# A three-stage decoder layer on eight cores: the projection stage reordered, and the output weight's scale moved into the attention stage

## The chip, the cores and the metric

The kernel runs on the eight NeuronCores of one Trainium2 chip. Each core has TensorE (PE), VectorE (DVE), ScalarE (ACT), GpSimd (POOL) and SyncE (SP, which issues most DMAs here). The metric is the device time of the slowest core in microseconds. The eight cores do not talk to each other: core 2b and core 2b+1 each take half of the 512 query tokens of batch b, own tokens first, and both compute the keys and values of all 512.

## The reference

For each batch: x plus a quantised self-attention, then plus a cross-attention over 64 context rows, then plus a routed low-rank expert. The change is in the first part alone:

```python
def _act_quant(x):                       # per token
    scale = QB / jnp.clip(jnp.max(jnp.abs(x), axis=-1, keepdims=True), 1e-05, None)
    q = jnp.clip(jnp.round(x * scale), -QB - 1, QB) / scale
def _weight_quant(w):                    # one scale for a whole matrix
    scale = 1.0 / jnp.clip(jnp.mean(jnp.abs(w)), 1e-05, None)
    q = jnp.clip(jnp.round(w * scale), -1.0, 1.0) / scale
def _bitlinear(x, w):
    return jnp.einsum('...i,oi->...o', _act_quant(x), _weight_quant(w))
normed = _layernorm(hidden_states, ln_w, ln_b)     # hidden_states is itself a layernorm of x
q, k, v = _bitlinear(normed, Wq), _bitlinear(normed, Wk), _bitlinear(normed, Wv)
q, k = _rope(q), _rope(k)
attn = softmax(q @ k.T / sqrt(32)); out = attn @ v          # 32 query heads, 8 key/value heads
return _bitlinear(out, Wo)
```

So no matrix can be quantised before the mean of its absolute values is known, and no token before its largest value is. Wq and Wo are 1024 x 1024, Wk and Wv 256 x 1024.

## The kernel before, in words

Every engine has one written stream of instructions; what orders them across engines is semaphores. Nothing is scheduled by a program, so the order in the source is the order of issue. There are three stages, `project`, `attend` and `finish`, with a barrier of all engines between them.

**project** (lines 141 to 648). x comes as four tiles of 128 tokens. DVE takes each tile's statistics and two chains of small instructions for the norm factors (`ln_factors`, two tiles each); ACT normalises, POOL multiplies by the norm weight (L437), DVE adds the norm bias (L535), takes the largest value (L536), ACT scales and rounds by adding and dropping a large constant (MAGIC), DVE makes 16-bit integers (L545), PE transposes them (L283) and ACT lays them out. The norm weight and bias come as 512 KB broadcasts each. Meanwhile the weights: ACT sums absolute values (L374, L391), PE adds over partitions (L276), DVE makes the scale (L525). For Wk and Wo a first guess of the mean sets a rounding grid (`spacing`, `round_row` L521) on which the exact sums are taken. A weight is then scaled plus MAGIC (POOL L440, ACT L349 or DVE L621), clipped (DVE L529), and MAGIC taken off into 16 bits (POOL L445, DVE L627). 32 products give keys and values of four token tiles (L306); 32 more give the queries, as eight chunks of Wq become ready (L322). DVE, POOL and ACT apply the rotary turn and split keys and queries into high and low 16-bit halves. The eight rows of Wo are rounded (`round_wo`, DVE) and summed (`sum_wo`, ACT L382) in between, and their total (`TOTAL_O`) must be there before the stage ends.

**attend** (687 to 1136). Per pair of query heads, 16 pairs by 4 key chunks are 64 steps. PE makes scores for a row maximum (L836) which DVE reduces (L1048, 64 of them and 8 up front before the first exponential), scores again with the maximum in (L864), ACT takes exponentials (L972, 64), POOL or DVE makes their low halves (L1029, L1052), PE weighs values. Beside that weights are streamed in pieces of 512 KB: first Wo (`woT`, 8 pieces, scaled by ACT L982, clipped by DVE L1072, laid by POOL L1036), then half of the cross-attention's Wq (4) and the expert's `ra` (2), which ACT and DVE split (L977, L1066).

**finish** (1149 on) is the cross-attention, the expert and the output. The change only renames places there.

## Time and profile before

| what | us |
|---|---|
| three runs | 298.62, 298.87, 309.93 |
| median | 298.87 |
| the profiled execution, its own time | 296.99 |
| its span, slowest core (core 1) | 295.1 |
| spans of the eight cores | 291.0 to 295.1 |
| DVE busy in the span | 232.2 (79%) |
| PE, ACT, POOL busy | 211.1, 164.5, 133.8 |
| last work of DVE in project | ends at 92.35 |
| first exponential of attend | starts at 103.22 |

The profiled execution's own time contains 1.9 us around the span. All times of rows are from the span's start, on core 1. `project` takes the first 92 us, `attend` from there to about 207, `finish` the rest. A row's "idle before" is time in which that engine had nothing it could start; what follows the arrow is whose event ended it.

### The profile page before, as it was taken

The page shows a single profiled execution, that of the slowest core. Times are in us where ns is not written, and L with a number is a line of the kernel's source. Part 1 is how long each engine was busy: PE and PEld are TensorE (multiplying, and loading weights), DVE is VectorE, ACT ScalarE, POOL GpSimd, SP SyncE. Part 2 cuts the span into 40 slices and gives each one's busy share as a digit, 9 for nine tenths or more (in the row PEclk, how much of TensorE's full clock was granted, in tenths as well). Part 3 has the DMA queues.
Part 4 walks back from the last instruction along what each step waited for, and adds up shares of the span by engine and source line. Part 5 has one row for each costly group of instructions (what it writes and reads, how often), then busy time and mean ns, then how long its engine had stood idle before and what let it go on. Part 6 is the DMA issues. An engine that isn't in the chain of part 4 may idle for free. (4 is left out here: it accounts for less than half of the span.)

```text
span 295.1 us, 5052 instructions; the slowest of 8 cores (291.0 to 295.1 us)
## 1 busy us (share of the span) xinstructions
PE 211.1 (72%) x1947; PEld 129.0 (44%) x1947; DVE 232.2 (79%) x476; ACT 164.5 (56%) x240; POOL 133.8 (45%) x100
## 2 busy tenths in 40 slices
...
GB/s 135 232 370 279 300 304 320 77 1 2 0 0 6 282 296 62 74 142 74 91 127 74 143 10 1 2 0 2 123 315 343 76 2 2 0 1 2 0 0 144
DMA packets 12664, 32.58 MB, mean 110 GB/s; under 512 B 5216, under 2 KB 5344, under 8 KB 12000
## 3 DMA queue, kind: packets, MB, share of 16 engines
...
HBM read 31.18 MB, written 1.05 MB: 109 GB/s over the span
## 5 line engine op out<-in xcount | busy, mean ns | idle before, releaser
L1029 POOL TENSOR_TENSOR a_lo<-a_pt 128x512 f16<-128x512 f32 x41 | 51.6, 1276 | 23.6 <-ACT a_pt L972 23.5
L972 ACT ACTIVATE a_pt<-a_psS,cst 128x512 f32<-128x512 f32 x64 | 41.8, 682 | 9.9 <-PE a_psS L864 9.6
L1048 DVE TENSOR_REDUCE a_nm<-a_psM 128x1 f16<-128x512 f32 x60 | 39.2, 683 | 4.3 <-PE a_psM L836 4.2
L836 PE MATMUL a_psM<-a_st 96*128 96x512 f16 x60 | 24.2, 414 | 7.3 <-DVE a_nm L1048 7.3
L877 PE MATMUL a_psO<-heads,a_pt 128*128 128x33 f16 x256 | 26.0, 181 | 4.0 <-DVE xt L1060 3.9
L864 PE MATMUL a_psS<-a_st 97*128 97x512 f16 x64 | 25.8, 403 | 3.1 <-ACT a_pt L972 2.0
L1499 POOL TENSOR_SCALAR b_raw<-b_raw 128x1024 f32<-128x1024 f32 x8 | 8.5, 1066 | 38.7 <-ACT Wo L1463 38.7
L877 PEld LDWEIGHTS a_psO<-heads,a_pt 128*128 128x128 bf16 x256 | 22.1, 98 | 8.8 <-DVE a_lo L1052 3.6
L879 PE MATMUL a_psO<-heads,a_lo 128*128 128x33 f16 x256 | 25.6, 179 | 0.0
L878 PE MATMUL a_psO<-heads,a_pt 128*128 128x32 f16 x256 | 25.6, 179 | 0.0
L1052 DVE TENSOR_TENSOR a_lo<-a_pt 128x512 f16<-128x512 f32 x23 | 25.2, 1104 | 0.0
L878 PEld LDWEIGHTS a_psO<-heads,a_pt 128*128 128x128 bf16 x256 | 21.2, 99 | 4.9 <-issue 0.6
L276 PE MATMUL p_psW<-p_wguess,p_ones 128*128 128x1 f32 x4 | 1.1, 355 | 30.5 <-ACT p_junk L374 29.2
L879 PEld LDWEIGHTS a_psO<-heads,a_lo 128*128 128x128 f16 x256 | 20.9, 97 | 0.0
L1282 PE MATMUL b_psQ<-b_zT_hi,wq_hi 128*128 128x256 f16 x64 | 17.5, 273 | 0.0
L1282 PE MATMUL b_psQ<-b_zT_hi,wq_lo 128*128 128x256 f16 x64 | 17.4, 273 | 0.0
L1282 PE MATMUL b_psQ<-b_zT_lo,wq_hi 128*128 128x256 f16 x64 | 17.4, 273 | 0.0
L955 ACT ACTIVATE a_st<-a_psT 96x1024 f16<-96x1024 f16 (+1 forms) x16 | 12.8, 801 | 8.2 <-PE a_psT L827 8.2
L1501 POOL TENSOR_TENSOR heads<-b_raw,Wo 128x1024 f16<-128x1024 f32 x8 | 17.0, 2130 | 0.7
L126 PE MATMUL p_psP<-p_Wt 128*128 128x512 f16 x54 | 14.7, 436 | 1.9 <-DVE p_turn_s L555 1.9
L1282 PE MATMUL b_psW<-Wo,b_oT_hi 128*128 128x512 f16 x32 | 12.1, 378 | 3.6 <-DVE b_oT_lo L1516 2.2
L276 PEld LDWEIGHTS p_psW<-p_wguess,p_ones 128*128 128x128 f32 x4 | 1.0, 311 | 30.7 <-issue 29.1
...
## 6 DMA issues: line engine op xcount, KB each, us to landing
p_raw_q<-wqT SPq DMA_DIRECT2D x8, 512.0 KB, 16.4
...
```

The costliest lines, as they stand in the source:

```text
L126: pe.matmul(bank[:], lhs, rhs, start=True, stop=True)
L836: pe.matmul(bank[:], st[0:96, g % ST_RING, 1 + pr, t * P:(t + 1) * P], st[0:96, g % ST_RING, 0, :], start=True, stop=True).then_inc(m_full, 1)
L864: pe.matmul(psS[step % 2][:], st[0:97, g % ST_RING, 0, c * P:(c + 1) * P], st[0:97, g % ST_RING, 1 + pr, :], start=True, stop=True).then_i ...
L877: pe.matmul(bank[:, t, :], pt_hi[h % 3][:, c, q], Vs[:, c, g, 0:DH + 1], start=(c == 0), stop=False)
L878: pe.matmul(bank[:, t, 0:DH], pt_hi[h % 3][:, c, q], Vs[:, c, g, DH + 1:], start=False, stop=False)
L879: mm = pe.matmul(bank[:, t, :], lo[:, h % 3, c, q], Vs[:, c, g, 0:DH + 1], start=False, stop=(c == NT - 1))
L972: act.activation(pt[:, h % 3, c, :], psS[step % 2][:], ACT.Exp, scale=cst[:, 0:1]).then_inc(s_free, 1)
L1029: ins = pool.tensor_tensor(lo[:, h % 3, c, :], pt[:, h % 3, c, :], pt_hi[h % 3][:, c, :], ALU.subtract)
L1048: dve.tensor_reduce(nm[:, g % 2, t, pr:pr + 1], bank_of(w)[0][:], AX.X, ALU.max, negate=True).then_inc(m_free, 1)
L1052: ins = dve.tensor_tensor(lo[:, h % 3, c, :], pt[:, h % 3, c, :], pt_hi[h % 3][:, c, :], ALU.subtract)
L1282: mm = pe.matmul(bank, l, r, start=(first and i == 0), stop=(last and i == len(terms) - 1))
L1501: pool.tensor_tensor(wout[1][:, k, :], raw[:, k, :], wout[0][:, k, :], ALU.subtract).then_inc(split_lo, 1)
```

## The change

In `project`:

- The norm weight and bias come as two 4 KB tiles [128 x 8]; PE makes rows of them in PSUM, by 16 transposes of broadcast columns. The two 512 KB broadcasts go.
- DVE centres x and multiplies by the weight in one instruction out of PSUM (`weigh_centred`, 4), then by the factor and adds the bias in another (`add_bias`, 4). ACT's `normalise`, POOL's `scale_ln` and one of the two chains go.
- ACT sums Wk, Wv, Wk again on its grid, and Wq by pairs of chunks, ahead of laying out tokens. DVE's two sums of Wq and the sum for Wo's guess go.
- POOL, not ACT, turns tokens into integers (`to_integers`); PE transposes the 32-bit numbers, and ACT takes MAGIC off while laying out. `quantise` (4 on DVE) goes.
- Wq goes by eight units of two chunks by 512 columns, so half of the queries' columns is whole after four. ACT scales five units and limits two, POOL scales three and limits five, DVE clips all and limits one.
- Ten products that nobody reads (`WARM_KEYS`) stand ahead of the keys' and values' products.
- Only the guess of Wo's mean stays. The scales of tokens are folded into `sx_k` and `sx_q`.

In `attend`:

- DVE rounds four rows of Wo ahead of the first maxima (`ROUNDS_EARLY`), and four at steps 0 to 3. ACT sums three before the first exponential (`SUMS_EARLY`) and five at steps 1, 3, 5, 7 and 9. At step 12 the total becomes the scale.
- The streamed pieces come as wq (4), ra (2), woT (8), in STEPS - 4 steps.

The core of the diff:

```diff
-            pool.wait_ge(ln_in, 32)
-            for t in range(NT):
-                scale_ln(t)
-            pool.wait_ge(scaled[WV], 1)
+            pool.wait_ge(raw_v_in, 16)
             divide(WV, raw_v[:])
...
-            limit(WV, 0, raw_v[:], Wt[:, :, KV:2 * KV])
-            limit(WK, 0, raw_k[:], Wt[:, :, 0:KV])
-            for t in range(NT):
-                turn_keys(t)
-            for k in range(KC - 1):
-                limit(WQ, k, raw_q[:, k, :], Wt[:, k, 2 * KV:])
-            keys_low()
+            to_integers(0)
+            to_integers(1)
+            limit(WV, raw_v[:], Wt[:, :, KV:2 * KV])
+            limit(WK, raw_k[:], Wt[:, :, 0:KV])
+            to_integers(2)
+            to_integers(3)
+            pool.wait_ge(scaled[WQ], 1)
+            scale_unit(3)
+            limit_unit(0)
...
+                dve.scalar_tensor_tensor(y[t], xt[:, t, :], mv[:, t, 0:1], lnw_rows, ALU.subtract, ALU.mult)
...
+                ins = dve.scalar_tensor_tensor(y[t], y[t], rs[:, t:t + 1], lnb_rows, ALU.mult, ALU.add)
...
+            largest(0)
+            largest(1)
+            token_scales(0)
             scale_of(WV, TOTAL_V, D * KV)
-            token_scale(2)
-            quantise(1)
+            weigh_centred(2)
+            weigh_centred(3)
             scale_of(WK, TOTAL_K, D * KV)
-            token_scale(3)
+            largest(2)
             dve.wait_ge(rounded[WV], 1)
             clip(WV, raw_v[:])
-            quantise(2)
             dve.wait_ge(rounded[WK], 1)
             clip(WK, raw_k[:])
-            quantise(3)
...
+            largest(3)
+            token_scales(1)
...
+            keep_warm(pe, WARM_KEYS, psX, ones[:].bitcast(F16)[:, 0:P], Wt[:, 0, 0:S])
...
-STREAM = (("woT", KC * D), ("wq", KC * D - LATE), ("ra", KC * (NE + E)))
+STREAM = (("wq", KC * D - LATE), ("ra", KC * (NE + E)), ("woT", KC * D))
+STREAM_STEPS = STEPS - 4
+ROUNDS_EARLY, SUMS_EARLY, SUM_STEPS, TOTAL_AT = 4, 3, (1, 3, 5, 7, 9), 12
...
+            for j in range(ROUNDS_EARLY):
+                round_wo(j)
             for w in range(PER_G):
                 maxima(w)
...
+                if step < ROWS_O - ROUNDS_EARLY:
+                    round_wo(ROUNDS_EARLY + step)
```

The stream of POOL up to the keys' and values' products, before (p_y and p_turn_s hold tokens, p_raw_v and p_raw_k the two weights, p_Wt their 16-bit form):

```order
L437 TENSOR_TENSOR p_y<-p_y,p_lnw 128x1024 [waits p_xhat,p_ln_in]
L437 TENSOR_TENSOR p_y<-p_y,p_lnw 128x1024 [waits p_xhat]
L437 TENSOR_TENSOR p_turn_s<-p_turn_s,p_lnw 128x1024 [waits p_xhat] x2
L440 TENSOR_SCALAR p_raw_v<-p_raw_v,wr 128x2048 [waits p_scaled2]
L440 TENSOR_SCALAR p_raw_k<-p_raw_k,wr 128x2048 [waits p_scaled1,p_raw_k_in]
L445 TENSOR_SCALAR p_Wt<-p_raw_v 128x8x256 [waits p_clipped2]
L445 TENSOR_SCALAR p_Wt<-p_raw_k 128x8x256 [waits p_clipped1]
```

and changed, up to the first unit of Wq:

```order
L467 TENSOR_SCALAR p_raw_v<-p_raw_v,wr 128x2048 [waits p_scaled2,p_raw_v_in]
L467 TENSOR_SCALAR p_raw_k<-p_raw_k,wr 128x2048 [waits p_scaled1,p_raw_k_in]
L463 TENSOR_SCALAR p_y<-p_y,p_sq 128x1024 [waits p_tok_scale] x2
L471 TENSOR_SCALAR p_Wt<-p_raw_v 128x8x256 [waits p_clipped2]
L471 TENSOR_SCALAR p_Wt<-p_raw_k 128x8x256 [waits p_clipped1]
L463 TENSOR_SCALAR p_turn_s<-p_turn_s,p_sq 128x1024 [waits p_tok_scale] x2
L475 TENSOR_SCALAR p_raw_q<-p_raw_q,wr 128x2x512 [waits p_scaled0]
```

The weight's two scalings came behind four multiplications of tokens; now the tokens' four conversions to integers stand behind the scalings, the last two behind both limits.

PE around the keys' and values' products, before (L283 transposes tokens, L306 is the products, L276 the sums over partitions):

```order
L283 MATMUL p_psT<-id,p_qi 128x128 x7
L276 MATMUL p_psW<-p_wguess,p_ones 128x1 [waits p_scaled2,p_guessed_o]
L306 MATMUL p_psP<-p_Wt,p_aT 128x512 [waits p_t_free,p_limited2,p_limited1]
L306 MATMUL p_psP<-p_Wt,p_aT 128x512 x7
L306 MATMUL p_psP<-p_Wt,p_aT 128x512 [waits p_t_free]
L306 MATMUL p_psP<-p_Wt,p_aT 128x512 x7
L306 MATMUL p_psP<-p_Wt,p_aT 128x512 [waits p_t_free]
L306 MATMUL p_psP<-p_Wt,p_aT 128x512 x7
L306 MATMUL p_psP<-p_Wt,p_aT 128x512 [waits p_t_free]
L306 MATMUL p_psP<-p_Wt,p_aT 128x512 x7
L276 MATMUL p_psW<-p_wsum_q,p_ones 128x1 [waits p_summed_q,p_scaled1]
```

and changed (L320 the last half tile's transposes, L127 products that nobody reads, L345 the keys and values, L311 the sum of Wq):

```order
L320 MATMUL p_psT<-id,p_turn_s 128x128 x3
L127 MATMUL p_psX<-p_Wt,ones 128x512 x10
L345 MATMUL p_psA<-p_Wt,p_aT 128x512 [waits p_limited2,p_t_free,p_limited1,p_ln_read]
L345 MATMUL p_psA<-p_Wt,p_aT 128x512 x7
L345 MATMUL p_psA<-p_Wt,p_aT 128x512 [waits p_t_free]
...
L345 MATMUL p_psA<-p_Wt,p_aT 128x512 x7
L311 MATMUL p_psW<-p_wpart,ones 128x1 [waits p_scaled1,p_summed_q]
L311 MATMUL p_psW<-p_wpart,ones 128x1 x3
L127 MATMUL p_psX<-p_Wt 128x512 x8
```

The sum for Wo's guess no longer stands ahead of the products; ten products more do. The total of Wq still stands behind all 32.

DVE at the start of attend, before (a_nm are row maxima, a_lo low halves, L1072 a clip of streamed Wo):

```order
L1043 MEMSET a_st 1x4x512
L1048 TENSOR_REDUCE a_nm<-a_psM 128x1 [waits a_m_full] x2
L1048 TENSOR_REDUCE a_nm<-a_psO 128x1 [waits a_m_full] x2
L1048 TENSOR_REDUCE a_nm<-a_psS 128x1 [waits a_m_full] x2
L1048 TENSOR_REDUCE a_nm<-a_psM 128x1 [waits a_m_full] x4
L1079 TENSOR_SCALAR mb<-a_mk 128x128 [waits a_mask_in]
L1048 TENSOR_REDUCE a_nm<-a_psM 128x1 [waits a_m_full] x9
L1052 TENSOR_TENSOR a_lo<-a_pt 128x512 [waits a_s_free]
L1048 TENSOR_REDUCE a_nm<-a_psM 128x1 [waits a_m_full]
L1072 TENSOR_SCALAR a_raw<-a_raw 128x1024 [waits a_scaled]
```

and changed (L151 rounds a row of Wo, some rows kept where half of the cross-attention's Wq will lie; L1113 is a low half of streamed Wq):

```order
L1090 MEMSET a_st 1x4x512
L151 TENSOR_SCALAR Wo<-Wo,step_o 128x1024 [waits nat_o_in0]
L151 TENSOR_SCALAR Wo<-Wo,step_o 128x1024 [waits nat_o_in1]
L151 TENSOR_SCALAR Wo<-Wo,step_o 128x1024 [waits nat_o_in2]
L151 TENSOR_SCALAR Wo<-Wo,step_o 128x1024 [waits nat_o_in3]
L1095 TENSOR_REDUCE a_nm<-a_psM 128x1 [waits a_m_full] x2
L1095 TENSOR_REDUCE a_nm<-a_psO 128x1 [waits a_m_full] x2
L1095 TENSOR_REDUCE a_nm<-a_psS 128x1 [waits a_m_full] x2
L1095 TENSOR_REDUCE a_nm<-a_psM 128x1 [waits a_m_full] x4
L1132 TENSOR_SCALAR mb<-a_mk 128x128 [waits a_mask_in]
L1095 TENSOR_REDUCE a_nm<-a_psM 128x1 [waits a_m_full] x2
L151 TENSOR_SCALAR wq_late_hi<-wq_late_hi,step_o 128x1024 [waits nat_o_in4]
```

Four roundings stand ahead of all maxima, four more between later ones.

## Rows read from the trace of the kernel before

**Rows 1.** Stretches: PE, PEld, DVE, ACT, POOL busy (count); granted clock; DMA share; GB/s
```profile
104.00:112.00 8.00, 7.05 (x39) 2.98 (x38) 7.06 (x12) 5.04 (x8) 3.12 (x3) 0.81 0.86 310
112.00:120.00 8.00, 6.34 (x62) 3.10 (x59) 6.95 (x11) 7.83 (x12) 4.40 (x4) 0.83 0.19 51
120.00:160.00 40.00, 35.11 (x549) 24.17 (x548) 39.73 (x68) 35.35 (x53) 33.42 (x29) 0.95 0.31 92
```

**Rows 2.** DVE's timeline: start, us, line, operation, tiles, count, idle before it
```profile
17.57 2.09 DVE L505 TENSOR_SCALAR p_va<-p_mv 128x2 f32<-128x2 f32 x1
...
24.65 1.23 DVE L535 TENSOR_TENSOR p_y<-p_y,p_lnb 128x1024 f32<-128x1024 f32 x1
25.91 1.22 DVE L536 TENSOR_REDUCE p_am<-p_y 128x1 f32<-128x1024 f32 x1
...
32.20 1.53 DVE L521 TENSOR_SCALAR p_nat_k<-p_nat_k,p_step_k 128x1024 f32<-128x1024 f32 x2
...
42.15 1.31 DVE L529 TENSOR_SCALAR p_raw_v<-p_raw_v 128x2048 f32<-128x2048 f32 x1
...
43.98 2.92 DVE L529 TENSOR_SCALAR p_raw_k<-p_raw_k 128x2048 f32<-128x2048 f32 x1
```

**Rows 3.** SP's issue of Wk's rows; DMA issues: KB each, us to landing
```profile
5.65 0.67 SPq L257 DMA_DIRECT2D p_nat_k<-wk_nat  x1
...
p_nat_k<-wk_nat SPq DMA_DIRECT2D x1, 1024.0 KB, 14.1
```

**Rows 4.** POOL's timeline in project
```profile
34.71 2.85 POOL L440 TENSOR_SCALAR p_raw_v<-p_raw_v,wr 128x2048 f32<-128x2048 f32 x1 [2.98 <-DVE wr L526]
...
43.55 2.26 POOL L445 TENSOR_SCALAR p_Wt<-p_raw_v 128x2048 f16<-128x2048 f32 x1 [1.17 <-DVE p_raw_v L529]
...
64.45 1.04 POOL L445 TENSOR_SCALAR p_Wt<-p_raw_q 128x1024 f16<-128x1024 f32 x1 [1.98 <-DVE p_raw_q L529]
...
69.61 5.74 POOL L445 TENSOR_SCALAR p_Wt<-p_raw_q 128x1024 f16<-128x1024 f32 x4 [0.63 <-DVE p_raw_q L529]
...
75.32 2.55 POOL L455 TENSOR_TENSOR heads<-p_turn_c,heads 128x1024 f16<-128x1024 f32 x1
```

**Rows 5.** PE's timeline; then L306 alone in two stretches
```profile
50.34 9.77 PE L306 MATMUL p_psP<-p_Wt,p_aT 128*128 128x512 f16 x32
...
50.30:55.85 5.55, 5.50 (x14) 1.97 (x15) 1.00 0.46 177
55.85:60.20 4.35, 4.26 (x20) 1.76 (x18) 1.00 0.03 13
```

**Rows 6.** DVE's timeline, scale of Wq to the end of project
```profile
61.98 0.15 DVE L525 TENSOR_SCALAR wm<-p_psW 128x1 f32<-128x1 f32 x1
...
63.68 0.68 DVE L529 TENSOR_SCALAR p_raw_q<-p_raw_q 128x1024 f32<-128x1024 f32 x1
...
68.12 4.89 DVE L529 TENSOR_SCALAR p_raw_q<-p_raw_q 128x1024 f32<-128x1024 f32 x4
...
75.93 2.49 DVE L627 TENSOR_SCALAR p_Wt<-p_raw_q 128x1024 f16<-128x1024 f32 x1
...
90.98 0.16 DVE L525 TENSOR_SCALAR wm<-p_psW 128x1 f32<-128x1 f32 x1 [2.16 <-PE p_psW L276]
...
91.67 0.68 DVE L647 TENSOR_TENSOR heads<-p_turn_c,heads 128x512 f16<-128x512 f32 x1
```

**Rows 7.** DVE's timeline at the start of attend
```profile
95.89 1.29 DVE L1048 TENSOR_REDUCE a_nm<-a_psM 128x1 f16<-128x512 f32 x2
...
104.10 1.29 DVE L1048 TENSOR_REDUCE a_nm<-a_psM 128x1 f16<-128x512 f32 x2 [3.34 <-PE a_psM L836]
```

**Rows 8.** ACT's timeline: a sum of Wk, keys' high halves, a sum of Wo's row
```profile
27.04 1.90 ACT L374 ACTIVATE p_junk<-p_nat_k 128x2048 bf16<-128x2048 f32 x1
...
69.17 1.90 ACT L361 ACTIVATE heads<-p_turn_c 128x2048 f16<-128x2048 f32 x1
...
86.32 1.04 ACT L382 ACTIVATE p_junk<-Wo 128x1024 bf16<-128x1024 f32 x1
```

More of the change, by code:

```diff
@@ L46 @@
 STEPS = HP * NT
+LATE = KC * D // 2
 class Chain:
@@ L138, with spacing, round_row, weight_scale @@
 ROWS_K, ROWS_O = KV // P, D // P
+def spacing(dve, ch, steps, pos, mean, total, size):
+    ch.link(dve.tensor_scalar(mean, total, 1.0 / size, None, ALU.mult))
+    ch.link(dve.tensor_scalar(steps, pos, mean, None, ALU.mult))
+    ch.link(dve.tensor_scalar(steps.bitcast(I32), steps.bitcast(I32), EXPONENT, None, ALU.bitwise_and))
+    return dve.tensor_scalar(steps, steps, 1.5, None, ALU.mult)
+def round_row(eng, row, step):
+    return eng.tensor_scalar(row, row, step, step, ALU.add, ALU.subtract)
+def weight_scale(dve, ch, wm, wr, n, total, size):
+    ch.link(dve.tensor_scalar(wm[:, n:n + 1], total, 1.0 / size, EPS, ALU.mult, ALU.max))
+    return dve.reciprocal(wr[:, n:n + 1], wm[:, n:n + 1])
+def rows_of_wo(keep):
+    places = [keep["Wo"]] + keep["late"]
+    rows = [p[:].bitcast(F32).rearrange("p (j n) -> p j n", n=D) for p in places]
+    return [r[:, j, :] for r in rows for j in range(r.shape[1])]
 def project(nc, a, keep):
@@ L329, in _ @@
-            total(TOTAL_O, [wsum[:, WO, j:j + 1] for j in range(ROWS_O)], [(summed[WO], j + 1) for j in range(ROWS_O)])
-            keep_warm(pe, WARM_PROJECT[1], psP[0], Wt[:, 0, 0:P], Wt[:, 0, 0:S])
+            keep_warm(pe, WARM_PROJECT, psT[0], Wt[:, 0, 0:P], Wt[:, 0, 0:S])
         @block.scalar
         def _(act):
-            def normalise(t):
-                act.wait_ge(ln_scale, t // 2 + 1)
-                act.activation(y[t], xt[:, t, :], ACT.Identity, scale=rs[:, t:t + 1], bias=va[:, t:t + 1]).then_inc(xhat, 1)
@@ new lines, in _ @@
+            for u in range(UNITS_Q):
+                if u not in SCALED_ON_POOL:
+                    scale_unit(u)
+                if u in (1, 2, 4, 6):
+                    values_high((1, 2, 4, 6).index(u))
+                if u - 1 in LIMITED_ON_ACT:
+                    limit_unit(u - 1)
+            act.wait_ge(pos_o_in, 16)
+            act.wait_ge(nat_o_in[0], 16)
+            act.wait_ge(summed_q, KC // 2)
+            act.activation(junk[:, 0, :], nat_o[0], ACT.Abs, accum_out=wsum_o[:, 0:1]).then_inc(guessed_o, 1)
@@ L630, in _ @@
+            for u in range(UNITS_Q):
+                clip_unit(u)
+                if u >= 3 and u < 7:
+                    turn_keys(u - 3)
             for i in range(HALF_TURNS):
@@ L771, in pieces_at @@
         def pieces_at(step):
-            return range(max(len(pieces) * step // STEPS, 0), max(len(pieces) * (step + 1) // STEPS, 0))
+            first, last = (min(max(len(pieces) * at // STREAM_STEPS, 0), len(pieces)) for at in (step, step + 1))
+            return range(first, last)
         def wait_piece(eng, i):
@@ L922, in _ @@
                     weigh(h - 2, c)
+                if step == TOTAL_AT:
+                    pe.wait_ge(summed_o, ROWS_O)
+                    for j in range(ROWS_O):
+                        mm = pe.matmul(wo_sum, keep["ones"][:], wsum_o[:, 1 + j:2 + j], start=(j == 0), stop=(j == ROWS_O - 1))
+                    mm.then_inc(wo_total, 1)
                 if CTX_AT <= step < CTX_AT + CTX_STEPS:
@@ L987, in _ @@
             lay_stack(1, 0)
+            for j in range(SUMS_EARLY):
+                sum_wo(j)
             lay_max(0)
```

510 lines of the change are left out of this document (263 added, 247 removed).

## The prediction

> **What bounds the kernel now.** I read the stretches first, then the timelines of DVE, POOL and PE in the first 92 us, then the same for the start of attend. In the heads' stage DVE is the limit: 39.73 of 40 us busy between 120 and 160, with POOL at 33.42 and ACT at 35.35 [rows 1]. Before that limit sets in there is room: in 104 to 112 DVE is idle for 0.94 of 8 us and ACT for 2.96, in 112 to 120 DVE for 1.05 and ACT for only 0.17 [rows 1]. Project has no single limit. It is a chain that changes engine: tokens, Wk and Wv on DVE and POOL, the 32 products of keys and values on PE, the scale of Wq at 61.98, units of Wq until DVE's last limit at 75.93 + 2.49 = 78.42, the turns and halves of queries until 91.67 + 0.68 = 92.35 [rows 6]. So I walk the changed order along that chain, then price what attend gets.
>
> **Prices that depend on the neighbour.** DVE's clip of one chunk takes 0.68 alone, and 1.22 each in the run of four (4.89); POOL's limit takes 1.04 alone and 1.43 each in its own run of four (5.74), the same stretch [rows 4, 6]. A clip of 2048 took 1.31, and 2.92 beside POOL's 2.26 [rows 2, 4]. So these two engines hardly run such instructions side by side: together they cost about the sum of what each costs alone. The Trainium skill, GPSIMD Engine Reference, section 1 (Specifications), says the same: GpSimd shares its SBUF interfaces with VectorE, and contends with DVE in a 2-port mode or with two SBUF inputs. By it the new centring and bias instructions, with one input in PSUM, would be free of this, which no run here shows. For these I take 1.23, what the addition that one of them stands in for took [rows 2].
>
> **Project, leg 1: the scale of Wv.** Wk's rows landed at 5.65 + 14.1 = 19.75 [rows 3]; 1 MB of broadcasts ahead of them goes, 3.4 us at some 310 GB/s [rows 1], so about 16.4. ACT then loads its table, sums Wk (2.1 [rows 8]), PE adds: DVE can read the guess near 21. The four tiles' statistics, done at 17.57 before [rows 2], two centrings and the one chain are then finished, so nothing is lost there but the wait. Then about 0.9 for the grid, two roundings 1.53, two bias additions and two largest values 4 x 1.23 = 4.9, scales 0.5: the scale of Wv at 28.9; before, POOL started its scaling, which waits for it, at 34.71 [rows 4].
>
> **Leg 2: keys and values.** From there POOL is the chain: 2.85 and about 2.8 for the two scalings, two conversions at 1.04 to 1.43, two limits of 2.26, two more conversions [rows 4]: 28.9 + 5.65 + 2.1 to 2.9 + 4.5 + 2.1 to 2.9 gives 43.3 to 44.9; 44. DVE beside it (two centrings, two largest values, two clips at 1.31 to 2.92, 28.9 + 10.9 to 14.1 with the small ones) is ready at 40 to 43, in time. Transposes and laying of the last tile, 2 us, an estimate above the 1.0 that eight 16-bit ones took: 46. The ten idle products follow. In the trace the 32 products took 9.77, of which the first 14 filled 5.55 and the next 20 (with those on the border) 4.35: 0.40 and 0.22 each, though the granted clock reads 1.00, the 2.4 GHz level, in both [rows 5]. The slow ones also came behind transposes and a pause, as the ten will, so I take the slow pace for the ten and four more: 14 x 0.40 + 28 x 0.22 = 11.8, so 57.8. Were all at the fast pace it would be 42 x 0.22 = 9.2, were all slow 16.8. The Trainium skill, TensorE: Matmul & The Clock Gate, Part 4, says that a transpose does not count as work for the clock; by that rule the ten begin slow, as I took them, and against it the sum would be 2.6 shorter. With the sum of Wq (0.6) and the scales (0.5) the units of Wq start at 58.9: 3.1 earlier than 61.98.
>
> **Leg 3: units of Wq.** Before, 61.98 to 78.42 is 16.4 with two roundings of Wo in it (1.5). Now eight clips at 0.68 and eight POOL instructions at 1.04, one after the other, are 13.8; DVE's own limit and the last unit's wait for it add 0.7, and the turns of the keys (four by 1.5 on DVE, of which I count a third, the rest lying beside POOL) 2. So 16.5, with 13.8 and 18.5 as ends: 75.4.
>
> **Leg 4: the tail.** Before: 92.35 - 78.42 = 13.93. Four roundings go (2 x 1.53 [rows 2]), but the first two covered PE's last products, so 1.1 comes back. The wait of 2.16 for Wo's total [rows 6] goes. New: the third turn waits for the keys' low half, which stands behind ACT's high half (1.90 [rows 8], itself behind a sum of Wo) and POOL's 2.55 [rows 4], which POOL begins only after the first query turn; it ends some 5.5 to 6 after the last limit and the turn could begin after 4: 1.7, between 0 and 2.5. So 13.9 - 3.1 + 1.1 - 2.2 + 1.7 = 11.4: project ends at **86.8, 5.5 earlier**.
>
> **Attend.** Before, the first maxima follow DVE's opening memset directly, at 95.89 [rows 7]; four roundings now stand between: +2.9 to the first exponential. Four more come among maxima in which DVE idled 0.94 + 1.05 = 2.0 [rows 1]: 3.1 less 2.0, +1.1. DVE is the limit behind them, so none of this is given back there. The scale at step 12: +0.5. ACT's three early sums fit in its gaps before the first exponential, while DVE is 3.34 idle too [rows 7]; the five later ones cost 5 x 1.24 = 6.2 (1.04 and 0.19 each [rows 8]) where ACT had 3.1 free: up to 3.1 too much, and I count half, 1.5, as the exponentials run some steps ahead of what DVE needs. The streamed pieces only change places; their clip and low half on DVE stay the same in number. **+6.0** in all, with ends 4.5 (ACT free) and 9.5 (ACT full, or roundings stretched beside POOL's memsets). Finish is unchanged.
>
> **Sum.** 296.99 - 5.5 + 6.0 = 297.5 for a profiled execution. That one stands 1.9 below the median of 298.87, so **299.4** for the median: the same within 2%, which is 6 us, about what a measurement of this kernel can tell from no change.
>
> **Rivals.**
> - *Project gains twice as much.* For it: DVE is rid of four conversions to integers, three sums, eight roundings and a chain, and if POOL and the products run at their prices alone, leg 2 loses 0.7 and 2.6, leg 3 2.7 and leg 4 1.7. Project then ends at 79.1, and with attend at +4.5 the profiled time is 288.2, the median 290.1. Two thirds of these suffice, together with attend's +4.5, for 292.9, the border of faster. Against it: the run of four on POOL did take 1.43 each, and the products' first stretch was slow [rows 4, 5]. 0.15.
> - *Attend gives back more, slower by over 2%.* One mechanism: ACT becomes the bound from step 1 on. It had 0.17 of 8 us free in 112 to 120 [rows 1]; five sums there push every exponential, and with it DVE and POOL behind it, by 3.1, and Wo's pieces, now last, find POOL with three of four low halves, so the end waits for POOL by 2 more. Attend +9.5 and project only 3 earlier: 303.5, median 305.4. It decides where ACT is over 15.8 of 16 us busy in the first two stretches of eight after the first exponential. 0.14.
> - *The products stay slow.* The ten do not bring the fast pace, the 42 take 16.8: five more on the chain, 302.5, median 304.4; with any other loss beyond the border. 0.08, of which half counts as slower.
> - *The gate stays where it was:* conversions on POOL wait for limits, products end at 60 as before; project gains 2, median 303. 0.1, still the same.
>
> **Range and chances.** The forecast has 0.53 and by itself 296 to 303. The range for 8 in 10 reaches towards both sides: **293.5 to 305**. Faster by over 2%: 0.15; slower: 0.14 + 0.04 = 0.18; the same: 0.67.
>
> **What would show it.** Right: the products' last ends near 58, the scale of Wq near 59, the last limit near 75, a third turn that waits for the keys' low half, the barrier near 87; then the first exponential some 13.8 behind project's end instead of 10.9, and DVE without gaps from there. Wrong: POOL idle before the two last conversions (DVE would be the chain of leg 2), products at 0.22 from the first, a last exponential less than 3 us further from the barrier than before, or ACT without any idle time in its first twenty steps.

## The result

The changed kernel took 309.1 us in the median of four runs (307.21 to 309.29), the kernel before 298.75 beside it: a ratio of 1.035 [1.029, 1.042]. It is **slower by 3.5%**, 10.5 us; the forecast was 299.4, within 2%. The profiled execution took 309.29 with a span of 307.4 on its slowest core, core 5, whose rows stand below. The ratios leave out executions that fell into a slower state of the chip (309.93 of the kernel before is one, and the profiled one of e8, 297.58, counts as another), while the medians in microseconds take in all.

Where the time lies I read in the same way for all kernels of this study: four points of time, each as the median over the eight cores of one profiled execution, and the differences between them. The end of `project` is marked by DVE's opening memset of `attend` (L1043 before, L1090 after); then come the way to the start of the first exponential, the stretch from there to the start of the last, and the rest of the span. The clock is the granted one of TensorE in 112 to 136, where 1.00 is 2.4 GHz and .50 is 1.2 GHz, and DVE's busy time is of the same 24 us.

| kernel | ratio to before [interval] | memset at | to first exp. | exps | rest | clock, 112 to 136 | DVE busy of 24 |
|---|---|---|---|---|---|---|---|
| before | 1 | 91.8 | 9.2 | 79.3 | 113.3 | .86 | 23.4 |
| **after** | 1.035 [1.029, 1.042] | 87.4 | 14.5 | 87.9 | 114.4 | .57 | 18.3 |
| e1_wo_in_project | .989 [.985, .992] | 87.2 | 9.4 | 80.5 | 114.5 | .98 | 23.9 |
| e2_one_sum | 1.025 [1.020, 1.030] | 87.5 | 14.6 | 83.3 | 117.0 | .70 | 21.6 |
| e3_warm_barrier | 1.036 [1.032, 1.039] | 87.7 | 14.5 | 87.2 | 117.4 | .55 | 18.1 |
| e4_rounds_spread | 1.027 [1.022, 1.033] | 87.2 | 10.0 | 89.1 | 116.4 | .72 | 20.5 |
| e5_stream_order | .994 [.991, .996] | 86.6 | 9.6 | 81.2 | 115.7 | .86 | 22.9 |
| e6_act_sums | .9995 [.997, 1.002] | 87.3 | 11.1 | 82.7 | 114.9 | .86 | 22.0 |
| e7_dve_rounds | 1.014 [1.009, 1.019] | 87.0 | 13.4 | 85.1 | 114.6 | .75 | 22.7 |
| e8_pe_sums | .986 [.983, .990] | 87.3 | 8.8 | 80.7 | 114.2 | .93 | 23.1 |
| e9_fillers | 1.028 [1.026, 1.030] | 87.0 | 14.0 | 87.2 | 115.8 | .58 | 18.1 |
| e10_no_warm_keys | .981 [.977, .985] | 85.2 | 9.3 | 80.1 | 114.4 | .97 | 23.8 |
| e11_total_first | .982 [.975, .989] | 84.2 | 8.9 | 81.2 | 114.4 | .90 | 23.2 |
| e12_before_cold | .999 [.997, 1.001] | 88.4 | 10.0 | 81.4 | 113.8 | 1.00 | 23.9 |

Medians of one execution each need not add up to the ratio of many; a difference of 1 us in "rest" is not read here. In e2, e3 and e4 the rest is 2 to 3 us longer than in the change, and why was not read. Below, what one kernel costs more than another is the difference of their ratios times 298.6 us. By the intervals of the two rows such a difference is good to 1.3 to 2.5 us either way.

For the change the row says: `project` gains 4.4, the way to the first exponential loses 5.3, the exponentials lose 8.6, the rest 1.1.

The stretches of the changed kernel, with the columns of [rows 1]:

```profile
104.00:112.00 8.00, 6.42 (x28) 2.86 (x29) 6.09 (x11) 5.66 (x10) 2.44 (x2) 0.69 0.31 129
112.00:120.00 8.00, 6.62 (x26) 2.81 (x26) 7.55 (x11) 6.18 (x11) 1.18 (x3) 0.52 0.00 0
120.00:160.00 40.00, 36.55 (x461) 24.84 (x461) 33.95 (x57) 29.80 (x49) 22.17 (x19) 0.75 0.24 70
...
112.00:136.00 24.00, 22.52 (x173) 13.40 (x174) 18.33 (x29) 17.52 (x30) 9.09 (x9) 0.51 0.16 46
```

Against [rows 1], DVE fell from 39.73 to 33.95 busy in 120 to 160, ACT from 35.35 to 29.80, POOL from 33.42 to 22.17. PE rose from 35.11 to 36.55 busy while it did fewer matmuls, 461 for 549, at a granted clock of 0.75 for 0.95. From 112 to 136 PE is 22.52 of 24 busy at the lower level, and DVE, the limit before, has 5.7 idle. Its timeline:

```profile
23.35 0.16 DVE L622 TENSOR_SCALAR p_guess<-p_psW 128x1 f32<-128x1 f32 x1 [1.33 <-PE p_psW L311]
...
31.13 0.16 DVE L582 TENSOR_SCALAR wm<-p_psW 128x1 f32<-128x1 f32 x1
...
60.07 0.16 DVE L582 TENSOR_SCALAR wm<-p_psW 128x1 f32<-128x1 f32 x1 [14.74 <-PE p_psW L311]
...
76.49 0.69 DVE L596 TENSOR_SCALAR p_Wt<-p_raw_q 128x1024 f16<-128x1024 f32 x1
...
82.10 0.75 DVE L603 SCALAR_TENSOR_TENSOR p_turn_c<-p_psX,p_sx_q,p_cs 128x512 f32<-128x512 f32 x1 [2.03 <-POOL heads L489]
...
87.92 1.28 DVE L670 TENSOR_TENSOR heads<-p_turn_c,heads 128x512 f16<-128x512 f32 x2
...
91.88 4.44 DVE L151 TENSOR_SCALAR Wo<-Wo,step_o 128x1024 f32<-128x1024 f32 x4
...
105.54 1.29 DVE L1095 TENSOR_REDUCE a_nm<-a_psM 128x1 f16<-128x512 f32 x2 [4.43 <-PE a_psM L865]
...
131.34 0.16 DVE L155 TENSOR_SCALAR wm<-a_psC 128x1 f32<-128x1 f32 x1 [3.00 <-PE a_psC L956]
```

The reader is to see two things. `project` has a hole: DVE waits 14.74 ahead of 60.07, from the last tokens until Wq's total. And at the start of `attend` the first maxima stand behind four roundings of 4.44. ACT, there:

```profile
99.14 1.02 ACT L990 ACTIVATE a_st<-a_psT 96x1024 f16<-96x1024 f16 x1 [6.11 <-PE a_psT L856]
100.06 1.04 ACT L1018 ACTIVATE a_junk<-Wo 128x1024 bf16<-128x1024 f32 x1
...
103.30 1.06 ACT L997 ACTIVATE a_st<-a_psT 1x512 f16<-1x512 f16 x2
104.65 0.60 ACT L1007 ACTIVATE a_pt<-a_psS 128x512 f32<-128x512 f32 x1 [0.29 <-PE a_psS L893]
...
131.79 0.60 ACT L1007 ACTIVATE a_pt<-a_psS 128x512 f32<-128x512 f32 x1 [2.21 <-PE a_psS L893]
```

ACT idles 6.11 ahead of laying the last keys and queries of the opening (L990, `lay_stack(1, 0)`). Three sums run behind that, from 100.06 on, and the maxima are laid (L997) right behind the last sum, at 103.30, though PE had transposed them from 101.16 to 102.17. PE's timeline:

```profile
48.99 3.25 PE L127 MATMUL p_psX<-p_Wt,ones 128*128 128x512 f16 x10
52.08 7.07 PE L345 MATMUL p_psA<-p_Wt,p_aT 128*128 128x512 f16 x32
...
101.16 1.01 PE L874 MATMUL a_psT<-id,a_nm 128*1 128x128 f16 x8 [2.06 <-DVE a_nm L1095]
...
127.75 3.55 PE L956 MATMUL a_psC<-wsum_o,ones 128*128 128x1 f32 x16
131.16 0.59 PE L893 MATMUL a_psS<-a_st 97*128 97x512 f16 x1
```

Wo's total over partitions is 16 passes of one column in 32 bits, 3.55 us at step 12. They stand in front of scores for which ACT waits (2.21 above), and DVE waits for the total itself (3.00).

### The profile page after: what moved, and what is told of

Its sections match the earlier page's. It is cut to its first block and busy times, and to the rows that moved or that the text cites. A ratio compares the mean times of both kernels' runs of the same rounds, so it can differ in the third digit from the quotient of the medians.

```text
span 307.4 us, 5035 instructions; the slowest of 8 cores (301.8 to 307.4 us)
## 1 busy us (share of the span) xinstructions
PE 225.0 (73%) x1957; PEld 141.3 (46%) x1957; DVE 222.3 (72%) x444; ACT 154.5 (50%) x235; POOL 127.0 (41%) x101
## 5 line engine op out<-in xcount | busy, mean ns | idle before, releaser
L1076 POOL TENSOR_TENSOR a_lo<-a_pt 128x512 f16<-128x512 f32 x41 | 49.7, 1232 | 39.5 <-ACT a_pt L1007 39.5
L1007 ACT ACTIVATE a_pt<-a_psS 128x512 f32<-128x512 f32 x64 | 37.3, 595 | 14.5 <-PE a_psS L893 13.7
L865 PE MATMUL a_psM<-a_st 96*128 96x512 f16 x60 | 28.5, 489 | 8.5 <-DVE a_nm L1095 7.6
L893 PE MATMUL a_psS<-a_st 97*128 97x512 f16 x64 | 28.3, 443 | 3.3 <-ACT a_st L997 1.9
L906 PEld LDWEIGHTS a_psO<-heads,a_pt 128*128 128x128 bf16 x256 | 22.8, 101 | 10.5 <-issue 4.1
L1099 DVE TENSOR_TENSOR a_lo<-a_pt 128x512 f16<-128x512 f32 x23 | 21.9, 955 | 0.0
L990 ACT ACTIVATE a_st<-a_psT 96x1024 f16<-96x1024 f16 (+1 forms) x16 | 12.9, 805 | 12.9 <-PE a_psT L856 12.7
L467 POOL TENSOR_SCALAR p_raw_v<-p_raw_v,wr 128x2048 f32<-128x2048 f32 x1 | 2.0, 1972 | 31.2 <-DVE wr L583 31.2
L865 PEld LDWEIGHTS a_psM<-a_st 96*128 96x128 f16 x60 | 6.4, 108 | 15.5 <-issue 12.3
L1339 PE MATMUL b_psW<-Wo,b_oT_lo 128*128 128x512 f16 x32 | 12.1, 379 | 0.0
L1339 PE MATMUL b_psW<-heads,b_oT_hi 128*128 128x512 f16 x32 | 12.1, 379 | 0.0
L88 DVE BATCH_NORM_STATS2 p_bn<-xt 128x6 f32<-128x512 f32 x8 | 5.1, 684 | 8.4 <-DMA xt<-x 8.3
```

The source lines that it names most:

```text
L865: pe.matmul(bank[:], st[0:96, g % ST_RING, 1 + pr, t * P:(t + 1) * P], st[0:96, g % ST_RING, 0, :], start=True, stop=True).then_inc(m_full, 1)
L893: pe.matmul(psS[step % 2][:], st[0:97, g % ST_RING, 0, c * P:(c + 1) * P], st[0:97, g % ST_RING, 1 + pr, :], start=True, stop=True).then_i ...
L906: pe.matmul(bank[:, t, :], pt_hi[h % 3][:, c, q], Vs[:, c, g, 0:DH + 1], start=(c == 0), stop=False)
L990: act.activation(st[0:96, g % ST_RING, first:first + num, :].rearrange("p a q -> p (a q)"), psT[0:96, 0:num * S], ACT.Copy).then_inc(t_fre ...
L1007: act.activation(pt[:, h % 3, c, :], psS[step % 2][:], ACT.Exp).then_inc(s_free, 1)
L1076: ins = pool.tensor_tensor(lo[:, h % 3, c, :], pt[:, h % 3, c, :], pt_hi[h % 3][:, c, :], ALU.subtract)
```

## The experiments

After the result I held theory W: Wo's rounding, summing and total cost far more in `attend` than the 6 us of the prediction, and the hole in `project` could take them. Its rivals were theory C, that the low clock behind the barrier is the cost and Wo's work harmless, and smaller ones on the stream's order and single pieces, as the expectations name them.

**e1_wo_in_project: the same work, in the hole.** The guess of Wo is reduced by DVE, the eight roundings stand ahead of Wq's scale, ACT sums seven rows in the hole, the total is made before the barrier with ten more idle products behind it, as before the change, and `attend` is as before, the order of the streamed pieces too.

```diff
+            dve.tensor_reduce(wsum_o[:, 0:1], nat_o[0], AX.X, ALU.add, apply_absolute_value=True).then_inc(guessed_o, 1)
...
+            for j in range(ROWS_O):
+                dve.wait_ge(nat_o_in[j], 16)
+                round_row(dve, nat_o[j], step_o[:, j:j + 1]).then_inc(nat_o_round, 1)
             dve.wait_ge(angles_in, 32)
             scale_of(WQ, TOTAL_Q, D * D)
```

> The changed first stage, with Wo's eight rounds, eight sums, total and scale put back into project, in the hole that the changed kernel leaves there (DVE idle 44.3 to 60.1, ACT 50.8 to 60.5), and attend as before the change (woT streamed first). Theory W (the work of Wo in attend, with what it does to PE's clock there, costs the whole loss): attend takes what it took before, project keeps its gain of 3.2, so about 296 in the median, 3 below the kernel before. Rival S (the new first stage itself brings attend into a bad state, for example because PE leaves it with a low clock): first to last exponential stays above 84 us, time 304 or more. Rival H (the hole cannot take the work without pushing the scale of Wq): project ends near 92 again, time 298 to 300.

Measured: 294.87 us, 0.989 [0.985, 0.992]; 4.67% or 13.9 us faster than the change. DVE on core 4, the slowest, with the roundings in the hole:

```profile
47.19 2.98 DVE L151 TENSOR_SCALAR Wo<-Wo,step_o 128x1024 f32<-128x1024 f32 x4
50.09 1.53 DVE L151 TENSOR_SCALAR wq_late_hi<-wq_late_hi,step_o 128x1024 f32<-128x1024 f32 x2
51.54 1.53 DVE L151 TENSOR_SCALAR wq_late_lo<-wq_late_lo,step_o 128x1024 f32<-128x1024 f32 x2
57.26 0.16 DVE L597 TENSOR_SCALAR wm<-p_psW 128x1 f32<-128x1 f32 x1 [4.19 <-PE p_psW L315]
```

All eight roundings fit (the rows' sum is 6.0), with 4.19 of the hole left; the memset comes at 87.2, for 87.4 after. In `project` the work is free. Theory W holds, with the order of the streamed pieces, which went back too (e5 prices it alone): the whole loss, and more, came from what the change put into `attend`.

**e2_one_sum: DVE adds the eight columns of sums, and PE makes 2 passes for 16.**

```diff
-                    for j in range(ROWS_O):
-                        mm = pe.matmul(wo_sum, keep["ones"][:], wsum_o[:, 1 + j:2 + j], start=(j == 0), stop=(j == ROWS_O - 1))
+                    pe.matmul(wo_sum, keep["ones"][:], wsum_1[:], start=True, stop=True).then_inc(wo_total, 1)
```

> The changed kernel, but DVE adds the eight sums of Wo first and PE adds over partitions once: 2 passes in place of 16 (3.4 us at step 12). Theory W: PE is the engine that all wait for at step 12, so 2.5 to 3 us go: 306. Rival C (the low clock sets the pace until step 20 or so, and what PE saves at step 12 is waited for elsewhere): under 1 us, 308 to 309.

Measured: 305.84, 1.025 [1.020, 1.030], about 1.0% or 3.1 us faster than the change. The passes took 0.56 there for 3.55. Removing 3 us of PE's work removed 3 us (good to 2.5), as theory W had it: in this stretch PE was on the path. The clock in 112 to 136 rose with it, to .70 for .57.

**e3_warm_barrier: 44 idle products at the end of `project` for 24.**

```diff
-WARM_PROJECT = 24
+WARM_PROJECT = 44
```

> The changed kernel with 44 products that nobody reads at the end of project in place of 24, so that PE works up to the barrier as it did before the change (it idled 5.5 us there). Theory C (the clock that fell at that idle time and stayed low to 136 costs most of the 8 us between first and last exponential): granted clock near 1.0 from 88 to 98 and above 0.8 in 112 to 136, time 302 to 304. Theory W: the clock falls all the same while PE waits for the rounds and sums behind the barrier; clock 0.5 in 100 to 108 and low in 112 to 136, gain under 1.5, 307.5 to 309.

Measured: 308.6, 1.036 [1.032, 1.039]: no gain. The median clock rose to .67 in 88 to 92 and was .50 again from 92 to 100. This form of theory C falls, though the clock behind it was not held up long enough for a full test (e9, e12).

**e4_rounds_spread: no rounding and no sum ahead of the first exponential; they go to steps 0 to 7 and 1 to 8.**

```diff
-ROUNDS_EARLY, SUMS_EARLY, SUM_STEPS, TOTAL_AT = 4, 3, (1, 3, 5, 7, 9), 12
+ROUNDS_EARLY, SUMS_EARLY, SUM_STEPS, TOTAL_AT = 0, 0, (1, 2, 3, 4, 5, 6, 7, 8), 12
```

> The changed kernel with no round of Wo ahead of the first maxima and no sum ahead of the first exponential: rounds at steps 0 to 7, sums at steps 1 to 8. Theory W with the start as its main place: first exponential 4.5 earlier after project's end (10.9 behind it, not 15.5); DVE has the same rounds later, where it idles for PE, so 4 of 10 come back: 305. Rival C: the start is earlier by 4, but the steps from there are PE's at half clock and ACT's with eight sums, so the last exponential moves by 2 or less: 307 to 309.

Measured: 306.86, 1.027 [1.022, 1.033]. The way to the first exponential fell by 4.5, to 10.0, and the exponentials took 1.2 longer: 4.5 is what the early part costs, and moving the work behind the first exponential gives only part of it back, 2.4 us by the ratios, which is no more than their spread of 2.5. The time lies between the two forecasts, and the last exponential came 3.5 earlier, not 2 or less. Who pays it later the rows don't say: DVE was 20.5 of 24 busy in 112 to 136, the clock .72.

**e5_stream_order: e1, and the streamed pieces in the order of the change, Wo's last.**

```diff
-STREAM = (("woT", KC * D), ("wq", KC * D - LATE), ("ra", KC * (NE + E)))
-STREAM_STEPS = STEPS
+STREAM = (("wq", KC * D - LATE), ("ra", KC * (NE + E)), ("woT", KC * D))
+STREAM_STEPS = STEPS - 4
```

> The kernel with Wo's work back in project (294.9), with the changed order of the streamed pieces alone put back into attend: wq, ra, woT in STEPS - 4 steps. If the late pieces of Wo cost what the changed kernel lost behind its last exponential, POOL and DVE meet them where POOL takes three of four low halves: 1 to 2.6 more, 296 to 297.5. If the order costs nothing by itself (the tail of the changed kernel comes from the low clock there): 294.5 to 295.5.

Measured: 296.89, 0.994 [0.991, 0.996], 0.53% or 1.6 us over e1, good to 1.3. That POOL's low halves are the reason, as the expectation says, was not read in its trace.

**e6_act_sums: e1, with ACT's eight sums done once more in `attend`, at the change's places.** They read rows 4 to 7 twice; they wait for no rounding, and nothing uses them.

```diff
             lay_stack(1, 0)
+            for j in range(SUMS_EARLY):
+                sum_wo(j)
             lay_max(0)
...
+                if step in SUM_STEPS:
+                    sum_wo(SUMS_EARLY + SUM_STEPS.index(step))
```

> The kernel with Wo's work back in project, with ACT's eight sums doubled into attend at the places of the changed kernel (three ahead of the first exponential, five at steps 1, 3, 5, 7, 9; their results are not used). Theory W as predicted: the first exponential 1 later, and 1.5 of the 6.2 us of later sums not covered: 2.5 more, 297.4. If ACT is the bound in these steps: 1 + 3 to 5, 299 to 301. If all is covered: 295.

Measured: 299.2, 0.9995 [0.997, 1.002], 1.1% or 3.3 us over e1. Half of it is the way to the first exponential, 9.4 to 11.1. ACT of e6, on core 1:

```profile
93.05 1.02 ACT L1009 ACTIVATE a_st<-a_psT 96x1024 f16<-96x1024 f16 x1 [3.03 <-PE a_psT L881]
93.97 1.04 ACT L1036 ACTIVATE a_junk<-wq_late_hi 128x1024 bf16<-128x1024 f32 x1
...
97.20 1.06 ACT L1016 ACTIVATE a_st<-a_psT 1x512 f16<-1x512 f16 x2
98.56 0.60 ACT L1026 ACTIVATE a_pt<-a_psS 128x512 f32<-128x512 f32 x1 [0.29 <-PE a_psS L918]
```

ACT idles 3.03 ahead of `lay_stack(1, 0)` at 93.05, and the sums stand behind that instruction, in the 3.2 us before the maxima are laid. In e1, without them, ACT idles 1.50 in that place (core 4):

```profile
94.98 1.06 ACT L1016 ACTIVATE a_st<-a_psT 1x512 f16<-1x512 f16 x2 [1.50 <-PE a_psT L899]
```

3.2 less 1.50 is the 1.7. The larger gap is there, on the wrong side of an instruction in the stream.

**e7_dve_rounds: e1, with DVE's eight roundings done once more in `attend`, at the change's places.** They round rows 4 to 7 twice, and nothing waits for them.

```diff
+            for j in range(ROUNDS_EARLY):
+                round_wo(j)
             for w in range(PER_G):
                 maxima(w)
...
+                if step < ROWS_O - ROUNDS_EARLY:
+                    round_wo(ROUNDS_EARLY + step)
```

> The kernel with Wo's work back in project, with DVE's eight rounds doubled into attend at the places of the changed kernel (four ahead of the first maxima, four at steps 0 to 3; they round again what is rounded). The four early ones took 4.4 there: by their rows 4.4 + 1 to 2 more, 300.5 to 301.5. Theory C on top (PE waits for them, its clock stays low, and the steps behind run at PE's pace): 302 to 304. If later idle time takes them up: 297 to 298.

Measured: 303.72, 1.014 [1.009, 1.019], 2.55% or 7.6 us over e1. The stretches on core 1:

```profile
100.00:112.00 12.00, 10.23 (x38) 3.82 (x39) 9.36 (x15) 6.58 (x11) 3.86 (x3) 0.50 0.51 182
112.00:136.00 24.00, 21.21 (x248) 12.73 (x246) 22.68 (x34) 18.68 (x28) 16.82 (x14) 0.71 0.22 68
```

No sum of ACT and no pass of PE is added here, and the clock falls all the same, to .50 in 100 to 112 on this core and .57 in the median (e1's is .94). Later maxima leave PE waiting (3.2 of 8 us busy in 92 to 100, e1 5.8, medians), and then PE works at half clock when there is work. So DVE's roundings by themselves are enough for a low clock up to 112; in 112 to 136 the median is .75, not the .57 of the change.

**e8_pe_sums: e1, with PE's 16 passes done once more at step 12.** Nothing waits for their result.

```diff
+                if step == TOTAL_AT:
+                    for j in range(ROWS_O):
+                        pe.matmul(wo_sum, keep["ones"][:], wsum_o[:, 1 + j:2 + j], start=(j == 0), stop=(j == ROWS_O - 1))
```

> The kernel with Wo's work back in project, with the 16 passes of PE that add Wo's eight sums doubled into attend at step 12 (their result is not used). At half clock they took 3.4 us in the changed kernel, and taking 14 of them out gave 3.2. If PE is the bound at step 12 here too: 2 to 3.4 more, 297 to 298. If PE has room there, because the clock is not low: under 1, 295 to 296; then the price of the 16 passes is one of the low clock.

Measured: 295.17, 0.986 [0.983, 0.990]: no cost. The passes on core 0:

```profile
117.31 1.93 PE L979 MATMUL a_psC<-wsum_o,ones 128*128 128x1 f32 x16
119.10 0.38 PE L918 MATMUL a_psS<-a_st 97*128 97x512 f16 x1
```

1.93 for 3.55, and scores of 0.38 for 0.59. The same instructions cost 3.1 us in the changed kernel (e2) and nothing here. Two things differ: PE is mostly at the higher level (.93 in 112 to 136 in the median, for .57), and DVE does not wait for the passes, as it does for 3.00 in the change. So the price is not theirs alone; how much of it is the clock's and how much the wait's, e8 does not say. The prices of e5 to e8 add up to 1.6 + 3.3 + 7.6 + 0 = 12.5 of the 13.9.

**e9_fillers: the change, with 44 idle products before the barrier and 8, 8 and 6 in PE's waits at the start of `attend`.**

```diff
-WARM_PROJECT = 24
+WARM_PROJECT = 44
...
+                if w == 6:
+                    fill(8)
                 rows(w)
             stack(1, 0)
+            fill(8)
             max_rows(0)
+            fill(6)
             scores(0)
```

> The changed kernel with PE kept at work by products that nobody reads: 44 in place of 24 up to the barrier, and behind it 8, 8 and 6 in the three waits before the first scores (2.1, 2.1 and 1.9 us long there). All of Wo's work stays in attend. Theory C (the low clock behind the barrier is a cause of the long way between first and last exponential, 87.9): the granted clock is above 0.85 in 90 to 104 and above 0.75 in 112 to 136, the way is 84 or less, and the time 304 to 306. Rival (the low clock only shows that PE waits for the others): the way stays at 87 to 88, 308 to 310, whatever the clock reads.

Measured: 306.86, 1.028 [1.026, 1.030], 0.7% or 2.1 us faster than the change. On core 6:

```profile
92.00:100.00 8.00, 7.42 (x39) 3.14 (x37) 5.85 (x10) 4.26 (x8) 1.08 (x2) 0.82 0.95 221
100.00:112.00 12.00, 8.59 (x46) 3.69 (x47) 10.33 (x17) 8.68 (x16) 3.79 (x3) 0.85 0.52 172
112.00:136.00 24.00, 22.96 (x223) 14.33 (x221) 18.09 (x31) 18.66 (x32) 10.59 (x10) 0.58 0.15 47
```

and the last of these stretches on core 4:

```profile
112.00:136.00 24.00, 20.47 (x256) 12.79 (x255) 20.95 (x35) 21.46 (x35) 12.23 (x10) 0.83 0.17 51
```

The clock was held up through 100 to 112, at .85 for .64 in the change (medians), and then the cores part. On five (1, 2, 3, 5, 6) it fell as before, to .57 to .59 from 112 to 136, with PE 22.96 of 24 busy, and the exponentials took 86.9 to 89.6. On three (0, 4, 7) it was .76 to .85, PE did more matmuls in less time (256 in 20.47 on core 4, 223 in 22.96 on core 6), ACT and DVE got more done, and the exponentials took 83.2 to 84.7, about what theory C forecast for a clock above .75 (84 or less); these cores' spans are 300.7 to 302.9, the others' 303.3 to 305.1. The time is that of the slowest core, so a warm start is worth 2 us, no more than the spread of 2.1; but where the clock stays up, the exponentials are some 4 to 5 us shorter in the same program.

**e10_no_warm_keys: e1 without the ten idle products ahead of the keys' and values' products.**

```diff
-WARM_KEYS, WARM_QUERIES, WARM_OUT, WARM_NORM = 10, 8, 10, 24
+WARM_KEYS, WARM_QUERIES, WARM_OUT, WARM_NORM = 0, 8, 10, 24
```

> The kernel with Wo's work back in project, without the ten products that nobody reads ahead of the keys' and values' products. In it those ten took 3.4 and the 32 then 7.07, 10.3 in all; if the first 14 of 32 run at the slow pace without them (as before the change, 9.8), the scale of Wq comes 0.5 earlier: 294 to 294.9, no difference to be seen. If the pace stays slow for all 32 (13.7), 3.4 later: 298.

Measured: 292.3, 0.981 [0.977, 0.985], 0.75% or 2.2 us faster than e1 (good to 1.6) and, with e11, the fastest. PE and two stretches of it, on core 1:

```profile
42.10 3.83 PE L324 MATMUL p_psT<-id,p_turn_s 128*128 128x128 f32 x16 [2.87 <-POOL p_turn_s L478]
45.73 0.31 PE L315 MATMUL p_psW<-wsum_o,ones 128*128 128x1 f32 x2
45.91 7.07 PE L351 MATMUL p_psA<-p_Wt,p_aT 128*128 128x512 f16 x32
...
45.00:45.70 0.70, 0.70 (x5) 0.70 (x4) 0.00 (x0) 0.70 (x1) 0.00 (x0) 0.50 1.02 322
...
45.90:47.00 1.10, 1.10 (x9) 0.51 (x8) 0.73 (x4) 1.10 (x4) 0.00 (x0) 1.00 0.79 317
```

PE on core 7, and the stretch of its transposes:

```profile
42.75 3.83 PE L324 MATMUL p_psT<-id,p_turn_s 128*128 128x128 f32 x16 [2.86 <-POOL p_turn_s L478]
46.66 7.76 PE L351 MATMUL p_psA<-p_Wt,p_aT 128*128 128x512 f16 x32
...
42.80:46.30 3.50, 3.50 (x16) 3.13 (x17) 1.18 (x1) 2.14 (x3) 1.00 (x1) 1.00 1.00 327
```

On four cores (0, 1, 3, 4) the 32 products take 7.07, as they do on all cores of the change and of e1 behind the ten: there they are no faster for them. On the other four they take 7.47 to 7.84, with some products of 0.62 to 0.63 where the others are 0.38. So the ten cost 2.3 to 3.6 on the chain, by core, and gave 0.8 at most. The clock on record for those four cores is 1.00 throughout, though their transposes take the 3.83 that they take on core 1 at .50: there the record does not fit the pace.

**e11_total_first: e1 with Wq's total ahead of the keys' and values' products, no idle products there, and Wo's roundings in three places (4 in the hole, 2 before the first turn, 2 before the third).**

```diff
+            pe.wait_ge(summed_q, KC // 2)
+            total(TOTAL_Q, [wpart[:, i:i + 1] for i in range(KC // 2)])
             keep_warm(pe, WARM_KEYS, psX, ones[:].bitcast(F16)[:, 0:P], Wt[:, 0, 0:S])
...
+                if i == 0:
+                    round_wo(4)
+                    round_wo(5)
                 if i == 2:
+                    round_wo(6)
+                    round_wo(7)
                     dve.wait_ge(k_lo, 1)
```

> The kernel with Wo's work back in project, with the total of Wq ahead of the 32 products of keys and values (its sums are done at 46.7, the products hold it to 56.2), no idle products around it, four of Wo's rounds ahead of the scale of Wq and four between the turns of queries. If the units of Wq wait only for that total, the scale of Wq comes at 50 to 51 in place of 57.3, the last limit near 68, project ends at 79 to 81, and the time is 288 to 290. Rival: the products of keys and values, which now run beside the units, hold ACT's high halves of values and with them the later units: project ends at 83 to 85, 292 to 293.

Measured: 293.56, 0.982 [0.975, 0.989], short of the expected 288 to 290, where the rival had it (292 to 293), and not told apart from e10. The scale of Wq and the last limit came as expected (51.62 and 68.7 on core 7), so the rival's reason, late units, is not what happened: the loss lies behind the last limit. On core 7, of DVE, PE and DVE again:

```profile
68.64 1.53 DVE L151 TENSOR_SCALAR wq_late_hi<-wq_late_hi,step_o 128x1024 f32<-128x1024 f32 x2
...
72.97 4.31 DVE L151 TENSOR_SCALAR wq_late_lo<-wq_late_lo,step_o 128x1024 f32<-128x1024 f32 x2
...
82.13 4.22 PE L127 MATMUL p_psT<-p_Wt 128*128 128x512 f16 x10
...
86.68 0.06 DVE L1115 MEMSET a_magic<- 128x1 f32 x1 [2.62 <-PEq L169]
```

Two roundings took 1.53 alone and 4.31 beside POOL's low half of the keys and its turn of queries, longer than the wait of 2.03 that they were put into; and the last ten idle products, 4.22 here, held the barrier 2.62 behind DVE. The memset still came 1.0 earlier than in e10 in the median (84.2 for 85.2), and the exponentials took 1.1 longer.

**e12_before_cold: the kernel before, without the 34 idle products at the end of `project`.**

```diff
-WARM_PROJECT = (24, 10)
+WARM_PROJECT = (0, 0)
```

> The kernel before, without the 34 products that nobody reads at the end of project, so that PE comes to the barrier after idle time, as in the changed kernel. Theory C in its simple form (the clock at the barrier decides): clock 0.5 in 92 to 104 and low on, attend 3 to 5 longer, 301 to 304. Theory W (attend's own work sets PE's waits, and the clock recovers once PE has enough to do): up to 1 more, 298.5 to 300.

Measured: 297.91, 0.999 [0.997, 1.001]: no change, from two parts that cancel. The memset came 3.4 earlier (88.4 for 91.8), since Wo's total had stood behind idle products, and the start and the exponentials took 0.8 and 2.1 longer. The clock in 92 to 100 was .50 in the median for .89, and in 112 to 136 it was 1.00, not .57. A cold barrier costs about 3 us, and by itself it does not bring the slow stretch of the change. Theory C in its simple form, the clock at the barrier, falls as the cause of that stretch; it names a part.

## Why the prediction was wrong

**`project` was nearly right.** The term was -5.5, the medians give -4.4 (core 5, the slowest, ended `project` at 89.2 for the forecast 86.8). The guess came late, read at 23.35 for the 21 of leg 1, and with it the scale of Wv, at 31.13 for 28.9. Leg 2 made up for part: ten and 32 products took 10.2, from 48.99 to 59.15, for the 11.8 (all at the fast pace would have been 9.2), and Wq's scale stood at 60.07 for 58.9. The last limit ended at 77.2 for 75.4, so leg 3's 16.5 became 17.1. The third turn waited 2.03, for 1.7, and for what leg 4 named. Of leg 2, the ten were priced at 4.0 (10 x 0.40) and took 3.25, and their purpose was taken on trust: in e10 the 32 take 7.07 without them on four cores and at most 0.8 more on the others. The sentence of the prediction on the Trainium skill, TensorE: Matmul & The Clock Gate, Part 4, does not fit four cores of e10: on core 1 the clock stood at .50 through the 16 transposes, with PE idle for 2.87 before them, and at 1.00 from the first product on, with nothing but those transposes and two one-column sums in between. There the transposes did raise it, and the measurement decides; on the four cores where the record does not fit the pace nothing is read of it.

**`attend` failed, in its terms:** +6.0 in the sum against +15.0 in the medians (5.3 + 8.6 + 1.1), or 13.9 between e1 and the change.

- *"Four roundings now stand between: +2.9 to the first exponential."* Measured 4.44 for the roundings, beside POOL's memsets of the opening, and 4.0 more on the way in e7; four took 2.98 in e1's hole. The prediction kept this only as its end of 9.5. The Trainium skill, GPSIMD Engine Reference, section 1 (Specifications), has the two engines share their SBUF interfaces; that agrees here, and e11's pair, 1.53 and 4.31, is its price in rows.
- *"ACT's three early sums fit in its gaps before the first exponential."* The gap is there and they are not in it: they stand behind `lay_stack(1, 0)`, which ends it, and run into the laying of the maxima. In e6 this alone is 1.7. With the 4.0 of the roundings that is more than the 5.3 of the change (e4 gives 4.5 of it back).
- *"3.1 less 2.0, +1.1."* The later roundings were to fill DVE's gaps of [rows 1]. The gaps came from the same chain that the roundings lengthen, so they moved and did not fill: in 104 to 120 DVE still idles 2.4 of 16 (6.09 and 7.55 busy) with four roundings among the maxima. All eight cost 7.6 (e7), for the 4.0 that the prediction had for them (2.9 + 1.1); their own time in the change is 8.2 (4.44, three times 0.80, 1.33). Nearly every microsecond of them is on the path.
- *"I count half, 1.5."* 3.3 (e6), about half of it the early three, which were to cost nothing.
- *"The scale at step 12: +0.5."* DVE's two instructions are that; the 16 passes of PE ahead of them, in the same diff, were not priced at all. They cost 3.1 in the change (e2); in e8, where the clock is up and nothing waits for them, nothing.
- *"The streamed pieces only change places."* 1.6 (e5). The number of instructions is what the prediction counted; where they land it did not price.

**What the rivals had.** The one that ended slower took ACT for the bound: 305.4. The sign was right and the mechanism not: by its own test ACT had to be over 15.8 of 16 us busy behind the first exponential, and was 11.84 in 104 to 120 (5.66 and 6.18). Part of its prices is there: half of e6's 3.3 for the five later sums, for which it had 3.1, and e5's 1.6 for Wo's pieces coming last, for which it had 2. The bound that took over for a time was PE, which no rival named, though [rows 1] has it at 35.11 of 40 with the clock at .95. Stretched as a score is, 0.59 for 0.38, that would be some 54 of 40, an estimate from these rows: more than there is time for. Of the prediction's own signs two failed plainly: the first exponential stood 15.5 behind project's end, not 13.8, and DVE was not without gaps from there (4.43 idle ahead of 105.54).

**What stays open.** The four prices add up to 12.5, the whole is 13.9; each is good to 1.3 to 1.9, so 1.4 may be interplay or spread. They come from work done a second time, without the waits between its parts (ACT's sums for DVE's roundings, PE's passes for the sums, DVE's scale for the passes), and what these waits cost was not tried by itself. And why the clock stays at the lower level through some 20 us in which PE is hardly idle, when in e1 and in the kernel before it returns sooner, no run settles. Shown is that DVE's roundings alone lower it up to 112 (e7), that 14 passes fewer raise it in 112 to 136 (e2, .70 for .57), that idle products at the start keep it up on three cores of eight (e9), and that on these the exponentials are shorter. Whether the clock sets the pace there or follows it, these rows don't separate; that single instructions take longer at the lower level, 0.59 for 0.38, speaks for the first.
